# Graph stage of a four-stage block: steps of two banks, gathers of 64 rows, the division on the edges, sums in PSUM, the output projection last

## The chip, the cores and the metric

The kernel runs on all 8 cores of one Trainium2 chip, one image of the batch on each core, with no exchange between them. The metric is the device time in microseconds of the slowest core. Three runs of the kernel before took 832.4 us in the median (831.25 to 834.93).

## The reference

Four stages follow each other: a non-local block, a triangle block, a graph attention block, a Fourier block. Only the graph block is touched. Its input x has, for each image, rows of 17 joints (24 with 7 added zero joints) with 64 channels. Four layers work on alternating edge lists: 49 skeleton edges in layers 0 and 2, 120 Cayley edges in layers 1 and 3. With 8 heads of 8 channels, each does

```python
qkv = x @ w_qkv.T                    # per head: q (16), k (16), v1 (8), v2 (8)
z = softplus(q[src] + k[dst])
s = einsum(z, a)                     # one number per edge and head
s = exp(s - s.max(axis=edges))
sigma = 1e-10 + segment_sum(s, src)
attn = s / sigma[src]
agg = segment_sum(attn * v2[dst], src)
x = layer_norm(x + (1 - 0.8) * v1 + 0.8 * agg, g, b)
outs.append(x[joints])
```

and the end is `layer_norm(concatenate(outs) @ proj_w.T + proj_b)`, where outs begins with the input, so five parts of 64 channels go into the projection.

## The kernel before

`conv_sequence` (L2043) calls the four stages one after another. In `graph_stage` the nodes are kept in `X`, with 128 partitions that hold two halves of 64 rows, and for each of two streams k (STREAMS = 2) 14 tokens (T2) of 64 channels. The order of the work on each engine is written out by hand: each engine has its own program of instructions in sequence, and semaphores tell it how far the others are. A layer is two fronts (stream 0, stream 1) and two backs. The matmuls are fp32, and each shows as two records in the trace; a transpose shows as one.

A front goes in steps that fill one PSUM bank: five tokens of 2 x 49 columns (skeleton, 3 steps) or two tokens of 2 x 120 (Cayley, 7 steps). TensorE gathers the two ends of every edge with a 128-row matmul against a 0/1 matrix, two matmuls for each token, into the two halves of the partitions (L1319); VectorE copies the bank to SBUF (L1550, in `gathered`); TensorE multiplies by the q and k weights (L1331, `queries_keys`); ScalarE takes Abs (L1463), exp (L1458) and Ln (L1466) of it, and VectorE adds max(z, 0) (L1555, `softplus`). There are two gather banks and four banks for z (Z_BANKS), so that four steps can be under way. After the steps, TensorE turns the nodes (L1288, `turn`) so that channels are on partitions, ScalarE copies them (L1433) to `xT`; TensorE weighs z into scores (L1340, `scores`), VectorE takes the maximum off (L1561, L1563, `less_maxima`), ScalarE takes exp (L1450). Then seven projection matmuls with block-diagonal weights (L1372) give v1, the layer's part of the output projection, and v2 for two tokens each; VectorE adds the first two to X and to `acc` (L1587, in layer 0 L1589 and L1590), ScalarE copies the third (L1478).

A back turns the scores so that edges are on partitions (L1302, copied by L1441), sums them by source node (L1385), takes the reciprocal (L1663, L1666), gathers v2 by edge (L1394), multiplies by the scores (L1652, `messages`), sums the messages by node (L1401), multiplies by 1 / sum (L1658, `sums_out`), adds x (L1679) and goes on with the norm: mean (L1595, L1598, L1601, `norm_centre`), squares on ScalarE for stream 0 (L1492) and on POOL for stream 1 (L1518), variance (L1606, L1609, `norm_spread`), root on ScalarE (L1485, L1488) or POOL (L1522), scale (L1629, `norm_scaled`), gain and bias on POOL (L1519, L1524, `layer_norm_end`). With the bias done, x_new lets TensorE begin the next layer's front of that stream. The norm's end of stream 1 is put in the first steps of the next layer's front on VectorE.

The stage's end turns the last nodes, multiplies them with `wlast` (L1422), adds this to acc (L1695) and the bias (L1698), and takes the last norm (L1634, L1636). `graph_constants` (L1709) loads and clears the weights while the non-local stage runs; `laid_out` (L2071) arranges them on the host.

## Time and profile before

| what | value |
|---|---|
| three runs, median | 832.4 us (831.25 to 834.93) |
| profiled execution, its own time | 832.94 us |
| its span on the slowest core (core 2) | 831.2 us |
| spans of all cores | 820.7 to 831.2 us |
| mean granted TensorE clock, core 2 | 0.901 |
| busy, core 2 | TensorE 672.2, weight loads 350.5, VectorE 544.3, ScalarE 343.5, POOL 284.7 us |

One execution was taken by the hardware profiler on the slowest of the cores. In it the stages follow each other without overlap of note: the graph stage lies between 484.4 and 781.8 us, and the Fourier stage after it. PE is TensorE, PEld its weight loads (which overlap with it), DVE is VectorE, ACT ScalarE, POOL GpSimd. PEclk is the TensorE clock that was granted, as a share of full speed. `nodes` is X and acc, `tokens` is yn, gat_banks is PSUM.

### The profile page before, as it was taken

To read this page: it belongs to the slowest core of one execution; us is meant where nothing else is said; L and a number is where in the kernel's file an instruction comes from. 1 tells how busy PE (TensorE), PEld (TensorE's weight loads), DVE (VectorE), ACT (ScalarE), POOL (GpSimd) and SP (SyncE) were. 2 spreads that over 40 slices of the span, in tenths; PEclk is the share of its full clock that TensorE was granted. 3 is DMA by queue.
4 is the path that set the end of the run, shared out by engine and by line. 5 is a ranking of instruction groups with operands and counts; after the bars stand their busy time and mean duration, and the time that the engine had idled before them with its cause. 6 is when DMAs were issued, how large, how long until landed. Compare 5 with 4: busy or idle time off the path is not lost. (4 is left out here: it accounts for less than half of the span.)

```text
span 831.2 us, 15328 instructions; the slowest of 8 cores (820.7 to 831.2 us)
## 1 busy us (share of the span) xinstructions
PE 672.2 (81%) x6248; PEld 350.5 (42%) x6249; DVE 544.3 (65%) x881; ACT 343.5 (41%) x741; POOL 284.7 (34%) x188
## 2 busy tenths in 40 slices
PE   8999999999998887999684567788867768883375
PEld 4533433333236666676542443233334323333362
DVE  4746656656467677899928554865694586488625
ACT  3144444444545357666323334145414316622113
POOL 5065675576672004889900000140032051003200
PEclk9769999999998899999986877979999979997598
DMA  3300000000000000000000000000000000000001
GB/s 68 66 15 2 1 1 2 1 1 1 1 1 2 2 2 1 3 3 3 3 1 1 0 1 1 0 2 1 0 1 1 0 1 0 1 1 0 2 1 40
DMA packets 14494, 4.85 MB, mean 6 GB/s; under 512 B 12632, under 2 KB 14425, under 8 KB 14425
## 3 DMA queue, kind: packets, MB, share of 16 engines
q1 hardware_dynamic: 13981, 3.67, 2.3%
q8 instruction: 50, 0.82, 0.4%
q10 hardware_dynamic: 444, 0.21, 0.2%
q14 instruction: 19, 0.16, 0.1%
HBM read 3.07 MB, written 0.80 MB: 5 GB/s over the span
## 5 line engine op out<-in xcount | busy, mean ns | idle before, releaser
L388 DVE TENSOR_REDUCE nl_part<-nl_banks 112x1 f32<-112x448 f32 x196 | 111.6, 618 | 74.4 <-PE nl_banks L213 73.7
L453 POOL TENSOR_TENSOR nl_added<-nl_added,nl_probs 128x448 f32<-128x448 f32 x112 | 127.2, 1136 | 54.5 <-DVE nl_nmax_cols L402 26.0
L362 ACT ACTIVATE nl_probs<-nl_banks 128x448 f32<-128x448 f32 (+1 forms) x175 | 85.8, 541 | 96.1 <-PE nl_banks L263 95.9
L213 PE MATMUL nl_banks<-nl_phi,nl_theta 32*112 32x448 f32 x392 | 110.9, 601 | 1.5 <-DVE nl_part L388 1.5
L1519 POOL TENSOR_TENSOR nodes<-tokens,gat_rows 128x896 f32<-128x896 f32 x8 | 16.7, 2082 | 257.1 <-DVE tokens L1601 257.1
L254 PE MATMUL nl_banks<-nl_theta,nl_phi 32*128 32x448 f32 (+1 forms) x350 | 94.1, 595 | 0.0
L964 POOL TENSOR_TENSOR nodes<-tri_area,tri_v2s 128x1792 f32<-128x1792 f32 x20 | 79.8, 4027 | 16.4 <-ACT tri_area L802 9.4
L964 DVE TENSOR_TENSOR tri_area<-tri_area,tri_banks 128x1792 f32<-128x1792 f32 x36 | 71.2, 2014 | 3.5 <-ACT tri_banks L868 3.2
L1319 PE MATMUL gat_banks<-gat_gather,nodes 128*64 128x98 f32 (+1 forms) x448 | 48.5, 370 | 28.4 <-POOL nodes L1524 14.3
L1331 PE MATMUL gat_banks<-gat_xg,gat_wqk 128*128 128x480 f32 (+2 forms) x80 | 44.5, 646 | 11.4 <-DVE gat_xg L1550 11.4
L1319 PEld LDWEIGHTS gat_banks<-gat_gather,nodes 128*64 128x64 f32 x448 | 29.8, 168 | 56.2 <-issue 28.6
L275 PE MATMUL nl_banks<-nl_probs,nl_g 128*32 128x448 f32 (+1 forms) x350 | 48.1, 567 | 0.5
L254 PEld LDWEIGHTS nl_banks<-nl_theta,nl_phi 32*128 32x128 f32 (+1 forms) x350 | 29.8, 189 | 44.0 <-ACT nl_probs L362 30.8
L1555 DVE SCALAR_TENSOR_TENSOR gat_z<-gat_banks,gat_az 128x480 f32<-128x480 f32 (+2 forms) x40 | 26.0, 649 | 31.9 <-ACT gat_az L1466 31.9
L213 PEld LDWEIGHTS nl_banks<-nl_phi,nl_theta 32*112 32x112 f32 x392 | 36.0, 176 | 24.5 <-DVE nl_part L388 17.7
L745 PE MATMUL tri_banks<-tri_area,tri_v1s 128*16 128x112 f32 x1152 | 35.6, 265 | 12.8 <-DVE tri_area L964 12.8
L1463 ACT ACTIVATE gat_az<-gat_banks 128x480 f32<-128x480 f32 (+2 forms) x40 | 22.6, 565 | 55.4 <-PE gat_banks L1331 55.4
L802 ACT ACTIVATE tri_area<-tri_banks 64x224 f32<-64x224 f32 x98 | 34.3, 350 | 24.0 <-PE tri_banks L709 23.0
L1372 PE MATMUL gat_banks<-gat_wvp,gat_xT 128*128 128x384 f32 x112 | 41.7, 528 | 0.0
L263 PE MATMUL nl_banks<-nl_less,nl_ones_b 3*128 3x448 bf16 (+1 forms) x175 | 35.3, 362 | 0.7 <-ACT nl_less L334 0.7
L745 PEld LDWEIGHTS tri_banks<-tri_area,tri_v1s 128*16 128x16 f32 x1152 | 26.8, 98 | 21.6 <-issue 11.3
L673 PE MATMUL tri_banks<-tri_area,tri_v1s 32*64 32x224 f32 x448 | 29.8, 399 | 6.6 <-DVE tri_S L1005 2.5
(236 smaller groups left out, 1203.1 us busy)
## 6 DMA issues: line engine op xcount, KB each, us to landing
out_dram<-fft_Y SPq DMA_DIRECT2D x8, 98.0 KB
gat_wvp<-in_graph_wvp_dram SPq DMA_DIRECT2D x2, 192.0 KB
nl_x_in<-in_x_dram SPq DMA_DIRECT2D x1, 320.0 KB
nl_x_in<-in_x_dram SPq DMA_DIRECT2D x1, 304.0 KB
nl_x_in<-in_x_dram SPq DMA_DIRECT2D x2, 128.0 KB, 4.6
gat_wqk<-in_graph_wqk_dram SPq DMA_DIRECT2D x1, 256.0 KB
fft_tab<-in_dft_dram SPq DMA_DIRECT2D x1, 146.0 KB, 2.1
tri_wo<-in_L_conv_Wo_dram SPq DMA_DIRECT2D x8, 8.0 KB
```

Source lines behind the costliest of these rows:

```text
L213: mm = pe.matmul(bank[0:TT, 0:NQ], projected[THETA][r:r + D, q:q + TT], projected[PHI][r:r + D, kc * NQ:(kc + 1) * NQ], start=True, stop=True)
L254: pe.matmul(at_of(c, m), projected[PHI][r:r + D, m * P:m * P + KT[m]], projected[THETA][r:r + D, cols], start=True, stop=False)
L263: pe.matmul(at_of(c, m), ones_b[r:r + PIECES, 0:KT[m]], less[r:r + PIECES, c * NQ:(c + 1) * NQ], start=False, stop=True).then_inc(score_mm, 1)
L275: mm = pe.matmul(ps[32 * k:32 * k + D, Y_BANK, 0:NQ], g[0:KT[m], m, :], probs[0:KT[m], tile_of(c, m) % PROBS, :], start=(q == 0), stop=(m ...
L362: act.activation(probs[0:KT[m], i % PROBS, :], ps[0:KT[m], S_BANKS[i % 4], 0:NQ], ACT.Exp).then_inc(probs_ready, 1)
L388: dve.tensor_reduce(part[:, t, kc:kc + 1], ps[0:TT, BANK[n], 0:NQ], AX.X, ALU.max).then_inc(dve_out, 1)
L453: pool.tensor_tensor(to, probs[:, tile_of(c, 0) % PROBS, :] if m == 1 else to, probs[:, tile_of(c, m) % PROBS, :], ALU.add).then_inc(adds_ ...
L745: mm = pe.matmul(ps[32 * g:32 * g + 2 * DK, bank, 0:2 * per * W].rearrange("p (e x) -> p e x", e=2)[:, :, n * W:(n + 1) * W], v1s_[:, at:a ...
L964: return engine.tensor_tensor(buffer_of(p, u), e, v, ALU.mult)
L1319: mm = pe.matmul(ps[64 * d:64 * d + C, 2 + n % 2, m * 2 * E[l]:(m + 1) * 2 * E[l]], X[:, k, n * TJ[g] + m, :], gat[g][d][:, :], start=True ...
L1331: pe.matmul(ps[:, Z_BANKS[n % ZB], 0:cw(l, n)], wqk_[:, l, :], xg[:, n % 2, 0:cw(l, n)], start=True, stop=True).then_inc(z_mm, 1)
L1372: mm = pe.matmul(ps[:, Z_BANKS[j % ZB], 0:6 * C], xT[:, k, j, :], wvp_[:, l, :, :].rearrange("p t n -> p (t n)"), start=True, stop=True)
```

## The change

Steps are now of two banks: ten tokens (skeleton, 2 steps) or four (Cayley, 4 steps: 4, 4, 4 and 2). The two halves of 64 rows go to different banks, and a gather is four matmuls of 64 rows and 49 or 120 columns for each token, each into one quadrant. There is one pair of gather banks (GATHER_BANK 2 and 3) and two pairs for z (4 and 5, 0 and 1). Every instruction of VectorE and ScalarE in the front takes both banks at once. The node turns are put between the steps, into one bank (7), and all layers' turned nodes are kept (`xT` has a layer index). In Cayley layers the scores of stream 0 are turned within the front of stream 1 (`early_turn`).

After the fronts, `values` makes v2 alone (14 matmuls of 64 rows, 64 columns each, and two copies of 448 columns by ScalarE), and `own` makes x + 0.2 v1 with the identity added to the weights, directly into PSUM banks (Y_BANKS) onto which `sums` then adds the messages. 1 / sum is spread from nodes to edges by two matmuls (`spread_sigma`) and multiplied onto the scores (`attention`) before the messages; the products of L1658, the adds of L1587 and of L1679 are gone, and `norm_centre` reads PSUM. The output projection is not done by layers any more: at the end of the stage `projected` runs for the four kept inputs of the layers, after the last centring of each stream, and for the last nodes after their turn, all summed in PSUM. `acc` and `wlast` are gone, the projection's bias is added straight from PSUM. In the constants, two loads and two clears go, and the multiplication and addition that put the identity into the v1 weights come. The message buffer doubles (128 x 1792) with its clear.

```diff
+    TT = [2 * (512 // (2 * ES[l % 2])) for l in range(L)]
+    ND = [-(-T2 // TT[l]) for l in range(L)]
+    NS = [(n + 1) // 2 for n in ND]
+    CW = [TT[l] * E[l] for l in range(L)]
...
+    GATHER_BANK, SCORE_BANK, TURN_BANK = 2, 6, 7
+    Z_BANKS = (4, 0)
+    V2_BANKS, VALUE_BANKS, Y_BANKS = (4, 0), (2, 0), (4, 6)
+    ZR = 4
+    SPREAD = 128
+
...
+                    wait(xT_out, xt_base(l, k))
+                else:
+                    wait(cent, l * STREAMS)
+                for m in range(min(4, PAIRS - 4 * j)):
+                    pair = X[:, k, 2 * (4 * j + m):2 * (4 * j + m) + 2, :].rearrange("p t c -> p (t c)")
+                    mm = pe.transpose(ps[:, GATHER_BANK if l == L else TURN_BANK, m * P:(m + 1) * P], pair, ident[:, :])
+                mm.then_inc(turn_mm, 1)
 
             def turn_scores(l, k):
 
                 turned, sbase = before(NTURN, l, k), before(NS, l, k)
-                for j, (s_, t0, nt, nq) in enumerate(TURNS[l]):
...
+            def gather(l, k, d):
+
+                if k == 0 and d == 0:
+                    wait(msg_done, l * STREAMS * 2)
+                if d == 0 and l:
+                    wait(x_new, (l - 1) * STREAMS + k + 1)
+                wait(xg_out, before(ND, l, k) + d)
+                for m in range(nt(l, d)):
+                    for u in range(2):
+                        for end in range(2):
+                            mm = pe.matmul(ps[64 * end:64 * end + C, GATHER_BANK + u, m * E[l]:(m + 1) * E[l]], X[u_rows(u), k, d * TT[l] + m, :],
+                                           gat[l % 2][end][u_rows(u), u * E[l]:(u + 1) * E[l]], start=True, stop=True)
+                mm.then_inc(xg_mm, 1)
+
+            def queries_keys(l, k, d):
+
+                base = before(ND, l, k)
+                wait(xg_out, base + d + 1)
+                wait(z_done, base + d - 1)
+                if k == 0 and d < 2:
+                    wait(cent, (l - 1) * STREAMS + 1)
+                for u in range(2):
+                    mm = pe.matmul(ps[:, Z_BANKS[d % 2] + u, 0:cw(l, d)], wqk_[:, l, :], xg[:, d % 2, u, 0:cw(l, d)], start=True, stop=True)
+                mm.then_inc(z_mm, 1)
+
+            def scores(l, k, s_):
+
+                wait(z_done, before(ND, l, k) + min(2 * s_ + 2, ND[l]))
+                wait(s_sub, before(NS, l, k) + s_)
+                if k == 0 and s_ == 0:
+                    wait(cent, l * STREAMS)
+                for d in range(2 * s_, min(2 * s_ + 2, ND[l])):
+                    for u in range(2):
+                        r = 32 * (2 * (d % 2) + u)
+                        mm = pe.matmul(ps[r:r + 32, SCORE_BANK, 0:cw(l, d)], ablk[:, l, :], z[:, d % ZR, u, 0:cw(l, d)], start=True, stop=True)
+                mm.then_inc(s_mm, 1)
...
+                if k == 0:
+                    gather(l, 0, 0)
+                for d in range(ND[l]):
+                    if d + 1 < ND[l]:
+                        gather(l, k, d + 1)
+                    queries_keys(l, k, d)
+                    if d < NT_:
+                        turn(l, k, d)
+                    if k and early_turn(l) and d == ND[l] - 2:
+                        turn_scores(l, 0)
                 if l == 0 and k == 0:
...
+                for s_ in range(NS[l] - 1):
+                    scores(l, k, s_)
                 if k == 0:
-                    x_ready(l, 1)
-                    for n in range(2):
-                        gather(n, 1)
+                    gather(l, 1, 0)
                 else:
-                    turn_scores(l, 0)
+                    if not early_turn(l):
+                        turn_scores(l, 0)
+                    sigma(l, 0)
+                    spread_sigma(l, 0)
+                scores(l, k, NS[l] - 1)
+
+            def values(l, k):
+
...
+                wait(z_done, before(ND, l, 1) + ND[l])
+                for j in range(PAIRS):
+                    for g in range(2):
+                        mm = pe.matmul(ps[:, V2_BANKS[k] + g, j * C:(j + 1) * C], xT[u_rows(g), l, k, j, :], wvp_[u_rows(g), l, 2 * C:3 * C], start=True, stop=True)
+                mm.then_inc(v2_mm, 1)
...
+                    mm = pe.matmul(ps[0:E[l], VALUE_BANKS[g] + u, 0:NV], gat[l % 2][1][u_rows(u), u * E[l]:(u + 1) * E[l]], v2[u_rows(u), k, g, :, :], start=True, stop=True)
+                mm.then_inc(v2g_mm, 1)
+
+
+            def own(l, k):
+
+                if k:
+                    wait(scaled, l * STREAMS + 2)
+                else:
+                    wait(v2_out, l * STREAMS * 2 + 2)
+                for j in range(PAIRS):
+                    for g in range(2):
+                        pe.matmul(ps[:, Y_BANKS[k] + g, j * C:(j + 1) * C], xT[u_rows(g), l, k, j, :], wvp_[u_rows(g), l, 0:C], start=(j == 0), stop=False)
+
+            def sums(l, k, g):
+
+                wait(msg_done, (l * STREAMS + k) * 2 + g + 1)
+                for u in range(2):
+                    mm = pe.matmul(ps[u_rows(u), Y_BANKS[k] + g, 0:NV], scat[:, l % 2, :], msg[:, g, u, :, :], start=False, stop=True)
+                mm.then_inc(agg_mm, 1)
...
+                    values(l, k)
+                for g in range(2):
+                    values_by_edge(l, 0, g)
+                own(l, 0)
+                turn_scores(l, 1)
+                sigma(l, 1)
+                for g in range(2):
+                    sums(l, 0, g)
+                spread_sigma(l, 1)
+                for g in range(2):
+                    values_by_edge(l, 1, g)
+                own(l, 1)
+                for g in range(2):
+                    sums(l, 1, g)
+
+            def projected(k, l):
+
+                for j in range(PAIRS):
+                    for g in range(2):
+                        mm = pe.matmul(ps[:, Y_BANKS[k] + g, j * C:(j + 1) * C], xT[u_rows(g), l, k, j, :], wvp_[u_rows(g), l, C:2 * C], start=(l == 0 and j == 0), stop=(l == L and j == PAIRS - 1))
+                return mm
+
...
+                wait(cent, (L - 1) * STREAMS + k + 1)
+                for l in range(L):
+                    projected(k, l)
...
+                projected(k, L).then_inc(last_mm, 1)
...
+                base = before(ND, l, k)
+                for n in range(ND[l] + 1):
                     if n:
-                        t = az[:, (n - 1) % ZB, 0:cw(l, n - 1)]
+                        t = az[:, (n - 1) % 2, :, 0:cw(l, n - 1)]
                         act.wait_ge(az_done, base + n)
                         act.activation(t, t, ACT.Exp, scale=-1.0).then_inc(expz_done, 1)
-                    if n < NJ[l]:
+                    if k and n == 1:
+                        score_exp(l, 0, NS[l] - 1)
+                    if k and early_turn(l) and n == ND[l] - 1:
+                        scores_by_edge(l, 0)
+                    if n < ND[l]:
                         act.wait_ge(z_mm, base + n + 1)
-                        if n >= ZB:
-                            act.wait_ge(z_done, base + n - ZB + 1)
-                        act.activation(az[:, n % ZB, 0:cw(l, n)], ps[:, Z_BANKS[n % ZB], 0:cw(l, n)], ACT.Abs).then_inc(az_done, 1)
+                        if n >= 2:
+                            act.wait_ge(z_done, base + n - 1)
+                        act.activation(az[:, n % 2, :, 0:cw(l, n)], ps[:, Z_BANKS[n % 2]:Z_BANKS[n % 2] + 2, 0:cw(l, n)], ACT.Abs).then_inc(az_done, 1)
                     if n:
                         act.wait_ge(expz_done, base + n)
                         act.activation(t, t, ACT.Ln, bias=one[:, 0:1]).then_inc(lnz_done, 1)
...
+                    if 1 <= n <= NT_:
+                        nodes_by_channels(l, k, n - 1)
+                for s_ in range(NS[l] - 1):
+                    score_exp(l, k, s_)
...
+                def gathered(d):
+
+                    dve.wait_ge(xg_mm, base + d + 1)
+                    if d >= 2:
+                        dve.wait_ge(z_mm, base + d - 1)
+                    dve.tensor_copy(xg[:, d % 2, :, 0:cw(l, d)], ps[:, GATHER_BANK:GATHER_BANK + 2, 0:cw(l, d)]).then_inc(xg_out, 1)
+
+                def softplus(d):
+
+                    dve.wait_ge(lnz_done, base + d + 1)
+                    dve.scalar_tensor_tensor(z[:, d % ZR, :, 0:cw(l, d)], ps[:, Z_BANKS[d % 2]:Z_BANKS[d % 2] + 2, 0:cw(l, d)], 0.0, az[:, d % 2, :, 0:cw(l, d)], ALU.max, ALU.add).then_inc(z_done, 1)
+
+                for n in range(ND[l] + 2):
+                    if n < ND[l]:
+                        gathered(n)
+                    if k and n == 0:
+                        less_maxima(l, 0, NS[l] - 1)
+                    if l and k == 0 and n == 0:
+                        norm_spread(1, l * STREAMS - 1)
+                    if l and k == 0 and n == 1:
+                        norm_scaled(1, l * STREAMS - 1)
+                    if n == ND[l] + 1:
+                        for s_ in range(NS[l] - 1):
+                            less_maxima(l, k, s_)
+                    if n >= 2:
+                        softplus(n - 2)
+
+            def sigma_out(l, k):
+
+                lk = l * STREAMS + k
+                dve.wait_ge(sig_mm, lk + 1)
+                if lk:
+                    dve.wait_ge(rsg_mm, lk)
+                step(dve.tensor_scalar(rs[:, :], ps[:, TURN_BANK, 0:T2 * HEADS], 1e-10, None, ALU.add))
+                dve.reciprocal(rs[:, :], rs[:, :]).then_inc(sig_done, 1)
+
+            def attention(l, k):
+
+                dve.wait_ge(rsg_mm, l * STREAMS + k + 1)
+                s_ = sT[0:E[l], k, :, :, :, :].rearrange("p g u t h -> p (g u t h)")
+                dve.tensor_tensor(s_, ps[0:E[l], TURN_BANK, SPREAD:SPREAD + 2 * T2 * HEADS], s_, ALU.mult).then_inc(scaled, 1)
+
+            def messages(l, k, g):
+
+                lk = l * STREAMS + k
+                dve.wait_ge(v2g_mm, 2 * lk + g + 1)
+                dve.wait_ge(scaled, lk + 1)
...
+            def norm_centre(k, n):
+
+                last = n >= LK
+                if not last:
+                    dve.wait_ge(agg_mm, 2 * n + 2)
+
+                by_t = lambda t: t.rearrange("p (i g) c -> p g i c", g=2)
+                src = by_t(y[:, :, :]) if last else ps[:, Y_BANKS[k]:Y_BANKS[k] + 2, 0:NV].rearrange("p g (i c) -> p g i c", c=C)
+                stats = lambda m: stat[:, k, m, :].rearrange("p (i g) -> p g i", g=2)
+                step(dve.tensor_reduce(stats(0), src, AX.X, ALU.add))
+                step(dve.tensor_scalar(stat[:, k, 1, :], stat[:, k, 0, :], -1.0 / C, None, ALU.mult))
+                dve.tensor_tensor(by_t(yn[:, k, :, :]), src, stats(1).unsqueeze(3).broadcast_to([P, 2, IT, C]), ALU.add).then_inc(cent, 1)
```

The back's order on VectorE is now written out for both streams: `sigma_out(0)`, `attention(0)`, `less_maxima(1)`, `messages(0)` twice, `sigma_out(1)`, `norm_centre(0)`, `attention(1)`, `messages(1)` twice, `norm_spread(0)`, `norm_scaled(0)`, `norm_centre(1)`.

## Rows read from the trace of the kernel before

**Rows 1.** Busy time by stage (windows); columns: from:to, length, busy (records) by engine, PEclk
```profile
484.40:541.60 57.20, 44.09 (x240) 22.31 (x240) 34.48 (x73) 20.51 (x48) 4.16 (x2) 0.86 0.00 1
541.60:616.00 74.40, 59.42 (x266) 24.61 (x266) 50.49 (x84) 33.37 (x71) 12.56 (x6) 0.94 0.00 1
616.00:675.80 59.80, 41.73 (x238) 21.73 (x238) 38.28 (x64) 19.12 (x47) 12.56 (x6) 0.90 0.00 1
675.80:751.30 75.50, 61.61 (x266) 25.09 (x266) 50.72 (x84) 33.49 (x71) 12.56 (x6) 0.90 0.00 1
751.30:781.80 30.50, 7.38 (x42) 6.61 (x42) 25.14 (x38) 5.98 (x13) 4.17 (x2) 0.62 0.00 0
```

**Rows 2.** Timeline of a step, layer 1 (start us, us, engine, line, what, xcount)
```profile
577.56 1.07 PE L1331 MATMUL gat_banks<-gat_xg,gat_wqk 128*128 128x480 f32 x2
...
577.90 0.66 DVE L1555 SCALAR_TENSOR_TENSOR gat_z<-gat_banks,gat_az 128x480 f32<-128x480 f32 x1 [1.52 <-ACT gat_az L1466]
...
578.57 1.03 PE L1319 MATMUL gat_banks<-gat_gather,nodes 128*64 128x240 f32 x8
578.67 0.57 ACT L1463 ACTIVATE gat_az<-gat_banks 128x480 f32<-128x480 f32 x1 [0.32 <-PE gat_banks L1331]
579.14 0.69 ACT L1466 ACTIVATE gat_az<-gat_az,gat_one 128x480 f32<-128x480 f32 x1
...
579.53 0.67 PE L1331 MATMUL gat_banks<-gat_xg,gat_wqk 128*128 128x480 f32 x1
```

**Rows 3.** Groups by line and shape, layer 1: xcount, busy us, mean ns, idle before
```profile
L1372 PE MATMUL gat_banks<-gat_wvp,gat_xT 128*128 128x384 f32 x28 | 9.6, 493 | 0.0
...
L1550 DVE COPY gat_xg<-gat_banks 128x480 f32<-128x480 f32 x14 | 8.9, 650 | 2.5 <-PE gat_banks L1319 2.5
...
L1601 DVE TENSOR_TENSOR tokens<-gat_y,gat_stat 128x896 f32<-128x896 f32 x2 | 2.2, 1091 | 0.1
...
L1492 ACT ACTIVATE gat_sq<-tokens 128x896 f32<-128x896 f32 x1 | 0.9, 950 | 2.3 <-DVE tokens L1601 2.3
```

**Rows 4.** Timeline, the projection of stream 0 in layer 1
```profile
567.60 4.78 PE L1372 MATMUL gat_banks<-gat_wvp,gat_xT 128*128 128x384 f32 x14
```

**Rows 5.** Timeline, the part by edges of layer 1
```profile
596.98 0.41 PE L1385 MATMUL gat_banks<-gat_sT,gat_scatter 128*64 128x112 f32 x4
...
597.75 0.85 DVE L1666 RECIPROCAL gat_rs<-gat_rs 128x112 f32<-128x112 f32 x1
...
598.97 1.16 DVE L1652 TENSOR_TENSOR gat_msg<-gat_banks,gat_sT 120x448 f32<-120x448 f32 x2 [0.38 <-PE gat_banks L1394]
...
603.60 1.09 DVE L1679 TENSOR_TENSOR gat_y<-gat_y,nodes 128x896 f32<-128x896 f32 x1
...
614.40 2.53 DVE L1679 TENSOR_TENSOR gat_y<-gat_y,nodes 128x896 f32<-128x896 f32 x1
```

**Rows 6.** Timeline of TensorE in other stages, runs of short records
```profile
267.01 0.69 PE L664 MATMUL tri_banks<-tri_wide,nodes 64*64 64x64 f32 x12
...
457.88 3.34 PE L795 MATMUL tri_banks<-tri_w,tri_S 128*128 128x64 f32 x28 [0.56 <-ACT tri_S L944]
...
812.37 3.08 PE L1936 MATMUL fft_banks<-fft_tab,fft_turned 128*29 128x112 f32 x109 [0.91 <-ACT fft_turned L1997]
```

**Rows 7.** TensorE by stretch: from:to, length, busy (records), PEclk, DMA share, GB/s
```profile
541.60:550.00 8.40, 7.68 (x27) 0.50 0.01 2
625.40:629.20 3.80, 0.03 (x1) 1.00 0.00 0
629.20:632.60 3.40, 2.89 (x36) 0.50 0.00 0
```

**Rows 8.** Groups by line and shape, layer 2
```profile
L1319 PE MATMUL gat_banks<-gat_gather,nodes 128*64 128x98 f32 x112 | 8.4, 327 | 7.6 <-POOL nodes L1524 7.6
```

**Rows 9.** Timeline, the end of the stage
```profile
758.37 3.36 PE L1422 MATMUL gat_banks<-gat_wlast,gat_xT 128*128 128x128 f32 x14 [5.98 <-ACT gat_xT L1433]
...
763.57 1.83 PE L1422 MATMUL gat_banks<-gat_wlast,gat_xT 128*128 128x128 f32 x14 [0.74 <-ACT gat_xT L1433]
```

More of the change, by code:

```diff
@@ L1496, in _ @@
                     front(l, k)
+                if not early_turn(l):
+                    scores_by_edge(l, 0)
+                for k in range(STREAMS):
+                    values_out(l, k)
+                score_exp(l, 1, NS[l] - 1)
                 scores_by_edge(l, 1)
@@ L1685, in _ @@
                     front(l, k)
-                for k in range(STREAMS):
-                    back(l, k)
+                sigma_out(l, 0)
+                attention(l, 0)
+                less_maxima(l, 1, NS[l] - 1)
+                for g in range(2):
+                    messages(l, 0, g)
+                sigma_out(l, 1)
+                norm_centre(0, l * STREAMS)
+                attention(l, 1)
+                for g in range(2):
+                    messages(l, 1, g)
+                norm_spread(0, l * STREAMS)
+                norm_scaled(0, l * STREAMS)
+                norm_centre(1, l * STREAMS + 1)
             norm_spread(1, LK - 1)
```

412 lines of the change are left out of this document (114 added, 298 removed).

## The prediction

> **What bounds the kernel now.** I read the busy time by stage first [rows 1]. The graph stage is the five stretches from 484.4 to 781.8 us: 297.4 us of the span of 831.2, in which lie layer 0 (skeleton edges, from the triangle stage), layer 1 (Cayley), layer 2 (skeleton), layer 3 (Cayley) and the end (last nodes, last norm). TensorE is busy for 44.1, 59.4, 41.7 and 61.6 us of the four layers: the longest of all engines, but with 13 to 18 us without it in each, and in the end it does almost nothing. Its granted clock is 0.86 to 0.94 in the layers and 0.62 at the end.
>
> Then the timeline of one step of a Cayley layer [rows 2]. From one q and k product to the next it is 1.97 us for two tokens: the product (two passes), then 8 gather records, with TensorE going on without a break. ScalarE's Abs and Ln (0.57, 0.69) and VectorE's copy and softplus (0.65 [rows 3], 0.66) fit into the step. So the front of a Cayley layer is bound by TensorE. After each front come the 7 projection matmuls, 14 records in 4.78 us [rows 4] (twice a layer, 28 records [rows 3]), with VectorE's adds and ScalarE's copies behind them; after both fronts the part by edges, a chain that goes back and forth between TensorE and VectorE: the sums of scores 0.41, the reciprocal 0.85, two message products 1.16, the sums, y + x, the norm [rows 5]. y + x takes 1.09 alone and 2.53 where POOL adds the bias of the other stream [rows 5].
>
> Third the clock: after TensorE stood nearly still for 3.8 us (625.4 to 629.2) the next 3.4 us were granted half, and the start of layer 1, too, ran at half for 8.4 us while TensorE was busy for 7.68 [rows 7].
>
> **The parts, at full clock.**
>
> Steps of two banks. ScalarE's and VectorE's instructions over 960 columns: the 896-column forms took 0.95 and 1.09 [rows 3], so by columns 1.02 (ScalarE's Abs; 1.05 for Ln) and 1.17, against twice 0.57 and 0.69 [rows 2] and 0.65 [rows 3]. A two-bank step saves ScalarE some 0.6 us and VectorE 0.3. But only two pairs of banks hold z, where before four single banks did. The product of step d+2 waits for softplus of step d, and that stands behind Ln of d, which on ScalarE is behind Abs of d+1. So a loop forms: softplus 1.17, handoff 0.25, product 1.84 (four records of 480 columns at 0.4 each, and 0.24 till the last is out, from the pair's 1.07 with its overlap in [rows 2]), Abs 1.02, Ln 1.05, handoffs 0.1: 5.4 us, and I take 5.8 where a copy of turned nodes or a gather is in the way. That is for four tokens; before it was 2 x 1.97 = 3.9. Below, 5.4 is the end; above, 6.4 (Abs and Ln at twice their one-bank time).
>
> A Cayley front: 5.4 us to the first product, 3 x 5.8, then 1.9 for the last Ln and softplus, so 24.7; stream 1 has its first gather done ahead and takes 24.5: 49.2 for both. Before, 14 steps x 1.97 and two projections of 4.78 make 37, with the start, the turns and the scores to it: most of what leaves TensorE is given back by the loop.
>
> Gathers of 64 rows. Four quadrants for each token, 120 or 49 columns each, two records each. In Cayley the four can go side by side: four tokens in 0.82 against 2 x 1.03 [rows 2], but off the loop, so nothing. In skeleton layers, bound by the nearest rows: 12 records of a 64x64 tile took 0.69, 58 ns each [rows 6], so 116 ns for a token if quadrants of different rows overlap, 28 ns for each of 8 records, so 224, if records merely follow each other (109 narrow records in 3.08 us [rows 6]); before, four records of 98 columns, 41 ns each at 2.4 GHz, so 163 (the 8.4 us of the 112 records [rows 8], 300 for a token, hold a start at half clock). I take 116: both skeleton fronts of a layer save 28 x 0.05 = 1.4 us.
>
> That rule of columns has a limit, which the Trainium skill gives: its page "TensorEngine Tiling (Array Packing)", section "Instruction Overhead", says that each matmul has about 60 cycles of overhead and that no tiling factor should be taken from a dimension that is already small. By it 49 columns would cost some 25 ns a record (an estimate from that page). No row here has a 49-column record.
>
> 1 / sum on the edges, and messages. Removed: two products on the sums, 448 columns and so 0.58 each as the messages, and y + x (1.09 or 2.53 [rows 5]) for each stream. Added: the spread of 1 / sum (two matmuls of 112 columns, 0.41 as the sums of scores [rows 5]), one VectorE product over 224 columns (under the 0.58 of one over 448 [rows 5]; I take 0.35), and two handoffs of 0.3: +1.4 on a chain that loses 1.2 + 1.1 or 2.5. Behind the spread of stream 0, TensorE's queue holds the scores of stream 1, and behind the multiplication VectorE's holds the maxima of stream 1; both wait some 2.9 us after the last softplus.
>
> Values and own. v1 with the identity (14 matmuls, 28 records) and v2 (28) for each stream take the place of one 14-record projection. 28 records of 128x64 weights took 3.34 us [rows 6], 119 ns each, weights bound. Here the weights are of 64 rows, in turn upper and lower half; the 58 ns of the 64x64 tile [rows 6] speak for loads that run side by side, so 28 x 56 ns + 0.24 = 1.8 us; at 119 it would be 3.3. Both values, one own and half of the other are on the path: between 0 and +1.5 x 3 = 4.5 us a layer, 18 in all. I take 0, since the halves' load can be issued ahead.
>
> Cayley back, summed from 49.2: reciprocal to 50.4, spread 51.3, scores 52.1, values with copies 55.4, values by edge 57.7, own and turned scores 62.2, sums 64.4, centre 66.9, own(1) and its messages 69.5 to 71, spread and scale of stream 0 73.1, POOL's bias 75.2. So 75.2 at full clock against 74.4 and 75.5 [rows 1], clock losses included there. A skeleton layer, by the same back with fronts of 11.4 and 11.6: 53.9 against 59.8; layer 0, that starts cold, 56.5 against 57.2.
>
> The end. The output's projection is now 28 records for each of four layers, 112 x 56 ns = 6.3 us for each stream, before the last turn. The first lies under norm work of stream 1, the second does not: last product of stream 0 at 12.8 against 10.4 after 751.3 [rows 9], of stream 1 at 16.8 against 14.1; VectorE's chain hides 1.5 of it, so +1.1 (at 119 ns a record +8). Removed there: adds to acc. The two loads and two clears that go, and three constant operations that come, lie in the nonlocal stage, whose work hides them: 0, and without that cover at most 1.09 for each [rows 3]. The message clear doubles, beside layer 0's first gathers: 0 to +1.1, one pass over 896 columns; taken 0, since nothing reads it before the layer's end.
>
> **The clock.** Every stage begins with the wait for nodes as before, so its start is at half as in [rows 7]: gathers and products of the first two steps double, +3 a layer, +2 in layer 0. Inside Cayley fronts TensorE works 3.3 of 5.8 us (1.84 + 0.82 + 0.6) and stands for 2.5, nearer to the 3.8 us of [rows 7] than any pause of today's loop. At half the loop would be 7.3, +1.5 for each of eight steps: between 0 and +12 a layer. I take +2, one stretch of 3.4 us in each front.
>
> **Sum against the profiled execution** (832.94 us, span 831.2; the median is 832.4, 0.5 less): layer 0 +1.3; layer 1 80.2 - 74.4 = +5.8; layer 2 56.9 - 59.8 = -2.9; layer 3 +4.7; end +1.1. In all +10.0, so 843.
>
> **Rivals.**
> 1. The clock holds, and the two-bank form pays. For it: TensorE's pause of 2.5 us is shorter than the one of [rows 7], and y + x with its 2.53 is gone. Against it: the loop. Then the layers are 75.2, 53.9, 56.5: -5.2, 828; if also own and both values are hidden (3 x 1.8 of each layer's path, half of it), 4 x 2.7 less: 817. I give 822. It decides from a loop of under 5.2 us. This is the other side.
> 2. The issue of records binds: 224 ns for each skeleton token, 28 tokens x 0.108 = +3.0 a layer, two layers +6: 849. For it: short records; against: the 0.69 us row. The rule of the Trainium skill's page named above would do the same: by its 25 ns a record, +2.4 a layer and 848.
> 3. Half-row weights load one after the other (119 ns): +18 and +7 at the end, 868. Against it stand the 58 ns.
> 4. No net change: the projections that leave pay for the loop exactly, 832.
>
> **Numbers.** Forecast 0.38, rival 1 0.36, rival 2 0.08, rival 3 0.04, rival 4 0.14. Half a per cent, 4.2 us, is about what a measurement of this kernel can tell from no change. Faster 0.36, same 0.14, slower 0.50. The forecast's own range is 837 to 856 (clock +0 to +4 in each front, own and values half exposed); the one for 8 in 10 reaches to rival 1: 814 to 858.
>
> **What would show it.** Right: q and k products 5.4 to 5.8 us apart in Cayley fronts, each waiting for softplus; stage lengths near 58, 80, 57, 80 and 32; half-clock stretches within the fronts. Wrong: products under 5 us apart, granted clock above 0.95 in the layers (rival 1), gathers of ten skeleton tokens over 2 us (rival 2), 28 own records over 3 us (rival 3).

## The result, and the profile after

The changed kernel takes 858.8 us in the median of five runs (856.4 to 867.0), the kernel before, run beside it, 834.9 us: a ratio of 1.0318 with a 95% interval of 1.0254 to 1.0383, so 3.2% slower. I had forecast slower, but with 843 us; the time lies just above the end of the wide range (814 to 858 us).

The windows by stage of the changed kernel, on its slowest core, from the first gather to the end of POOL's bias and so on, with the columns of [rows 1]:

```profile
482.80:545.60 62.80, 45.25 (x452) 27.49 (x452) 26.00 (x35) 18.18 (x42) 4.15 (x2) 0.72 0.00 1
545.60:629.60 84.00, 60.54 (x478) 35.69 (x479) 39.60 (x50) 29.89 (x55) 12.56 (x6) 0.74 0.00 1
629.60:691.80 62.20, 44.41 (x450) 27.68 (x450) 27.38 (x37) 16.87 (x41) 12.55 (x6) 0.71 0.00 1
691.80:774.20 82.40, 61.18 (x558) 37.66 (x558) 39.80 (x49) 29.90 (x55) 12.57 (x6) 0.79 0.00 1
774.20:807.20 33.00, 15.96 (x220) 14.52 (x218) 20.78 (x31) 6.31 (x13) 4.16 (x2) 0.71 0.00 0
```

The graph stage is 324.4 us where it was 297.4 [rows 1]; the loss of 25.8 us between the two profiled spans (857.0 and 831.2; the profiled execution itself took 858.8) is all in it. All five stretches grew: by 5.6, 9.6, 2.4, 6.9 and 2.5 us. In the layers VectorE's work fell (39.6 us in layer 1 where it was 50.5), ScalarE's fell by 2 to 4 us, TensorE's busy time hardly moved. But TensorE's granted clock fell from 0.94, 0.90 and 0.90 in layers 1 to 3 to 0.74, 0.71 and 0.79.

The timeline of TensorE in the front of stream 1 of layer 1 shows how. It answers to [rows 2]:

```profile
577.83 1.05 PE L1325 MATMUL gat_banks<-gat_gather,nodes 64*64 64x120 f32 x32
578.81 1.88 PE L1337 MATMUL gat_banks<-gat_xg,gat_wqk 128*128 128x480 f32 x4
583.22 0.90 PE L1282 MATMUL gat_banks<-ident,nodes 128*128 128x128 f32 x3 [2.53 <-ACT gat_xT L1464]
584.05 1.08 PE L1325 MATMUL gat_banks<-gat_gather,nodes 64*64 64x120 f32 x16
585.06 2.60 PE L1337 MATMUL gat_banks<-gat_xg,gat_wqk 128*128 128x480 f32 x4
590.17 1.08 PE L1297 MATMUL gat_banks<-ident,gat_se 128*120 128x128 f32 x4 [2.51 <-ACT gat_xT L1464]
```

and ScalarE in the same stretch:

```profile
580.72 0.97 ACT L1497 ACTIVATE gat_az<-gat_banks 128x960 f32<-128x960 f32 x1 [0.72 <-PE gat_banks L1337]
581.59 1.09 ACT L1500 ACTIVATE gat_az<-gat_az,gat_one 128x960 f32<-128x960 f32 x1
582.58 0.59 ACT L1464 ACTIVATE gat_xT<-gat_banks 128x512 f32<-128x512 f32 x1
583.05 1.00 ACT L1488 ACTIVATE gat_az<-gat_az 128x960 f32<-128x960 f32 x1
587.70 0.97 ACT L1497 ACTIVATE gat_az<-gat_banks 128x960 f32<-128x960 f32 x1 [3.63 <-PE gat_banks L1337]
588.56 1.09 ACT L1500 ACTIVATE gat_az<-gat_az,gat_one 128x960 f32<-128x960 f32 x1
```

From Abs (L1497) to Abs it is 7.0 us for four tokens, where [rows 2] had 2 x 1.97. Ln (L1500) of one step stands behind Abs of the next: at 587.70 the Abs begins, and only after it comes the Ln on which softplus and the next free banks wait. Meanwhile TensorE stands for 2.5 us twice; the product takes 1.88 us before the first pause and 2.60 after it. The clock by stretch on TensorE (columns as in [rows 7], 0.50 is half clock, 1.2 GHz; the stretches between those shown were granted full clock):

```profile
572.90:583.10 10.20, 7.08 (x84) 1.00 0.01 2
583.10:586.50 3.40, 3.28 (x21) 0.51 0.00 0
590.00:596.80 6.80, 5.98 (x24) 0.50 0.00 0
600.20:613.90 13.70, 13.60 (x94) 0.50 0.01 1
```

The last of them is the part by edges: 13.7 us at half clock in which TensorE had matmuls throughout (13.60 us busy), so that their longer times fall on the path. It begins at the end of another pause. After the sums of scores TensorE waits 3.39 us for VectorE's reciprocal before it can spread 1 / sum to the edges (L1312); the 56 records that make v2 (L1384) then take 6.24 us:

```profile
600.30 1.14 PE L1312 MATMUL gat_banks<-gat_rs,gat_gather 128*120 128x112 f32 x4 [3.39 <-DVE gat_rs L1632]
603.12 6.24 PE L1384 MATMUL gat_banks<-gat_wvp,gat_xT 64*128 64x64 f32 x56
```

### The profile page after: what moved, and what is told of

Its sections match the earlier page's. It is cut to its first block and busy times, and to the rows that moved or that the text cites. A ratio compares the mean times of both kernels' runs of the same rounds, so it can differ in the third digit from the quotient of the medians.

```text
span 857.0 us, 17219 instructions; the slowest of 8 cores (842.6 to 857.0 us)
## 1 busy us (share of the span) xinstructions
PE 683.7 (80%) x7348; PEld 393.1 (46%) x7349; DVE 499.4 (58%) x745; ACT 331.8 (39%) x697; POOL 282.9 (33%) x186
## 5 line engine op out<-in xcount | busy, mean ns | idle before, releaser
L453 POOL TENSOR_TENSOR nl_added<-nl_added,nl_probs 128x448 f32<-128x448 f32 x112 | 127.1, 1135 | 51.9 <-DVE nl_nmax_cols L402 25.1
L1608 DVE SCALAR_TENSOR_TENSOR gat_z<-gat_banks,gat_az 128x960 f32<-128x960 f32 (+3 forms) x24 | 23.5, 978 | 64.0 <-ACT gat_az L1500 64.0
L1325 PE MATMUL gat_banks<-gat_gather,nodes 64*64 64x49 f32 (+1 forms) x896 | 34.3, 318 | 32.5 <-PEq L511 14.1
L1337 PE MATMUL gat_banks<-gat_xg,gat_wqk 128*128 128x480 f32 (+3 forms) x96 | 49.4, 650 | 6.7 <-DVE gat_z L1608 6.7
L1497 ACT ACTIVATE gat_az<-gat_banks 128x960 f32<-128x960 f32 (+3 forms) x24 | 19.8, 826 | 87.2 <-PE gat_banks L1337 87.2
L1325 PEld LDWEIGHTS gat_banks<-gat_gather,nodes 64*64 64x64 f32 x896 | 28.4, 194 | 47.5 <-issue 35.9
L275 PE MATMUL nl_banks<-nl_probs,nl_g 128*32 128x448 f32 (+1 forms) x350 | 47.5, 560 | 0.5
L263 PE MATMUL nl_banks<-nl_less,nl_ones_b 3*128 3x448 bf16 (+1 forms) x175 | 34.9, 357 | 0.7 <-ACT nl_less L334 0.7
L709 PE MATMUL tri_banks<-ident,tri_S 128*64 128x128 f32 x224 | 32.7, 283 | 2.3 <-ACT tri_S L849 2.3
```

The lines of the kernel that those rows point to most:

```text
L263: pe.matmul(at_of(c, m), ones_b[r:r + PIECES, 0:KT[m]], less[r:r + PIECES, c * NQ:(c + 1) * NQ], start=False, stop=True).then_inc(score_mm, 1)
L275: mm = pe.matmul(ps[32 * k:32 * k + D, Y_BANK, 0:NQ], g[0:KT[m], m, :], probs[0:KT[m], tile_of(c, m) % PROBS, :], start=(q == 0), stop=(m ...
L453: pool.tensor_tensor(to, probs[:, tile_of(c, 0) % PROBS, :] if m == 1 else to, probs[:, tile_of(c, m) % PROBS, :], ALU.add).then_inc(adds_ ...
L1325: mm = pe.matmul(ps[64 * end:64 * end + C, GATHER_BANK + u, m * E[l]:(m + 1) * E[l]], X[u_rows(u), k, d * TT[l] + m, :], gat[l % 2][end][u ...
L1337: mm = pe.matmul(ps[:, Z_BANKS[d % 2] + u, 0:cw(l, d)], wqk_[:, l, :], xg[:, d % 2, u, 0:cw(l, d)], start=True, stop=True)
```

## The experiments

Twelve kernels were run beside the kernel before, in three groups of four, each group on one chip; a ratio is to the kernel before on the same chip, while the layers of different groups come from different chips. "Layers" is the sum of the four layers, each the median over the eight cores' traces of the time between the ends of POOL's bias of stream 0; "half" is how much of it the records show at half clock, likewise.

| kernel | ratio to before, 95% | layers 0 / 1 / 2 / 3, us | layers | half |
|---|---|---|---|---|
| before | 1 | 54.3 / 75.3 / 63.8 / 75.7 | 269.1 | 52.6 |
| the changed kernel | 1.0318 (1.0254 to 1.0383) | 59.3 / 81.1 / 61.1 / 82.4 | 283.9 | 137.0 |
| e2_order | 1.0030 (0.9987 to 1.0073) | 59.3 / 73.1 / 62.2 / 72.1 | 266.7 | 113.2 |
| e1_fill | 1.0052 (0.9992 to 1.0112) | 59.6 / 75.4 / 56.3 / 75.8 | 267.1 | 30.2 |
| e3_turns | 1.0581 (1.0446 to 1.0715) | 62.2 / 86.0 / 64.0 / 88.7 | 300.9 | 157.6 |
| e4_rows128 | 1.0440 (1.0339 to 1.0541) | 60.1 / 86.8 / 62.1 / 85.3 | 294.3 | 109.7 |
| e8_order_fill | 0.9915 (0.9862 to 0.9968) | 58.2 / 69.4 / 58.3 / 70.8 | 256.7 | 21.7 |
| b2_fill | 0.9982 (0.9941 to 1.0024) | 55.5 / 73.7 / 63.0 / 73.7 | 265.9 | 17.5 |
| e7_nospread_fill | 1.0006 (0.9952 to 1.0060) | 57.3 / 74.2 / 55.6 / 74.2 | 261.3 | 28.5 |
| e9_rows128_fill | 1.0146 (1.0068 to 1.0224) | 61.2 / 79.9 / 57.8 / 78.8 | 277.7 | 21.7 |
| v1_order_lean | 0.9726 (0.9632 to 0.9820) | 59.1 / 64.3 / 57.1 / 64.3 | 244.8 | 43.6 |
| v2_order_lean_tail | 0.9748 (0.9623 to 0.9872) | 58.2 / 64.7 / 56.1 / 64.0 | 243.0 | 38.1 |
| e10_lean | 0.9898 (0.9834 to 0.9962) | 58.1 / 72.8 / 54.8 / 71.7 | 257.4 | 41.4 |
| b3_lean | 1.0013 (0.9963 to 1.0064) | 54.3 / 75.3 / 63.9 / 73.7 | 267.2 | 35.1 |

**ScalarE's order.** The loop of the front on ScalarE, in short (n counts the steps); the copies of turned nodes and one exp of the scores move with it.

```diff
-    if n < ND[l]:  Abs(n)
-    if n:          Ln(n - 1)
+    Abs(n); Exp(n); Ln(n)
```

> Only the order of ScalarE's three functions in the front is changed: Abs, exp, Ln of one step, then Abs of the next, where the changed kernel puts Abs of the next step ahead of Ln of this one. Theory A (the loop over the two pairs of z banks closes once a step only because Ln(d) stands behind Abs(d+1), which waits for softplus(d-1)): the loop then closes once in two steps, softplus to softplus falls from 5.0 to 7.0 us to 3.3 to 4.0 us in Cayley fronts, 8 steps a layer x some 2 us = 12 to 18 us less in each Cayley layer, little in skeleton layers: 824 to 838 us for the kernel instead of 858.8. Theory B (the loss is the granted clock alone, the order doesn't matter): softplus stays over 5 us apart, change within 4 us: 855 to 863.

The ratio fell from 1.032 to 1.003, by some 24 us; the Cayley layers lost 8.0 and 10.3 us, the skeleton layers nothing (layer 2 took 1.1 more). Softplus (the rows L1605 on VectorE, layer 1, stream 0) to softplus is 3.4 to 3.7 us:

```profile
559.32 1.16 DVE L1605 SCALAR_TENSOR_TENSOR gat_z<-gat_banks,gat_az 128x960 f32<-128x960 f32 x1
...
562.97 1.16 DVE L1605 SCALAR_TENSOR_TENSOR gat_z<-gat_banks,gat_az 128x960 f32<-128x960 f32 x1 [1.31 <-ACT gat_az L1495]
566.37 1.16 DVE L1605 SCALAR_TENSOR_TENSOR gat_z<-gat_banks,gat_az 128x960 f32<-128x960 f32 x1 [2.24 <-ACT gat_az L1495]
```

So theory A holds for the mechanism: two pairs of banks are enough, if Ln does not wait for a product that itself waits for the softplus before. In size it fell short: 18 us over the two Cayley layers where 24 to 36 were expected. I had counted eight loops a layer, but a front of four steps has only three intervals between its softpluses, and the third does not shrink (2.33 us in stream 0 of both kernels); that leaves four. The time at half clock stayed at 113 us of the four layers.

**Idle work for TensorE.**

```diff
+            def fill(n, bank):
+                for _ in range(n):
+                    pe.matmul(ps[:, bank, 0:240], ident[:, :], gat[1][0][:, :], start=True, stop=True)
...
+                if j and l < L:
+                    fill(8, SCORE_BANK)
                 if j:
                     wait(xT_out, xt_base(l, k) + j)
```

(and 6 before the early turn of scores, 9 before the spread, 16 at the end of layers 0 to 2, into banks that nobody uses at that point; ahead of the 9, TensorE also waits for the softplus that frees their bank).

> The changed kernel with idle work for TensorE put into its waits: matmuls of 240 columns whose results nobody reads, 8 before the second turn of nodes in each front, 6 before the early turn of scores, 9 before the spread of 1 / sum and 16 at the end of a layer (0.2 us each at full clock). Theory B (the half clock that follows TensorE's idle stretches is what the slower layers cost): the time at half clock in the four layers falls from about 137 us to under 70, the layers shorten by 0.3 us for each of those us, 838 us (832 to 846). Theory A alone (the loop, whatever the clock): 858 to 866, since work is added and the loop is as long.

The ratio is 1.005: more work, and some 22 us less. The time at half clock fell to 30 us, the layers by 16.8 us, 0.16 for each us at half where 0.3 was expected. The added matmuls and the added wait can only delay what stands behind them in TensorE's queue, so the gain comes from the clock. Theory B holds too: the two theories were not rivals. The trace of e8_order_fill showed that each of these matmuls takes 0.41 us, not 0.2 as I had reckoned (8 of them are 16 records, 3.40 us, and the turn comes only behind them):

```profile
547.53 3.40 PE L1273 MATMUL gat_banks<-gat_gather,ident 128*128 128x240 f32 x16
550.77 0.49 PE L1289 MATMUL gat_banks<-ident,nodes 128*128 128x128 f32 x3
```

so part of the gain was given back. With 3, 3, 5 and 8 of them instead:

> The changed kernel's own order with idle work of the right size (3, 3, 5 and 8 matmuls where e1_fill had 8, 6, 9 and 16), to have the clock's share without the delays of too much of it: if the clock's share of the loss is what e1_fill showed or more, Cayley layers at 74 to 77 us, skeleton layers at 55 to 58, ratio 0.990 to 1.005. If so little work leaves the half-clock stretches in the fronts: Cayley layers at 78 to 82, ratio 1.010 to 1.020.

0.990, with Cayley layers of 72.8 and 71.7 us, a little less than expected: with most of its clock back, and ScalarE's order untouched, the change is about 1% faster than the kernel before. The windows by stage, on the slowest core:

```profile
491.30:548.30 57.00, 45.67 (x490) 29.99 (x490) 25.88 (x35) 18.13 (x42) 4.15 (x2) 0.87 0.00 1
548.30:620.20 71.90, 55.98 (x522) 34.97 (x522) 39.66 (x50) 29.80 (x55) 12.59 (x7) 0.95 0.00 1
620.20:676.90 56.70, 44.57 (x488) 29.28 (x488) 28.11 (x38) 16.84 (x41) 12.57 (x6) 0.88 0.01 1
676.90:749.50 72.60, 57.64 (x584) 36.73 (x586) 39.74 (x50) 29.81 (x55) 12.56 (x6) 0.93 0.01 1
749.50:781.00 31.50, 14.51 (x220) 13.24 (x218) 20.78 (x32) 6.31 (x13) 4.17 (x2) 0.76 0.00 1
```

In all 289.7 us against 324.4: 34.7 us between the slowest cores (26.5 us of layers between the medians of the cores) is what the clock gave back, with the time of the idle work in it and 41.4 us of the layers still at half. Most of it came back in the part by edges. In layer 1 the same 105 records, from the spread of stream 0 to the end of its `own` product, took 14.40 us in the changed kernel (first line) and 8.50 us here (second line, clock 1.00), the 56 records of v2 3.34 us instead of 6.24:

```profile
600.30:614.70 14.40, 14.40 (x105) 0.53 0.01 1
596.80:605.30 8.50, 8.13 (x105) 1.00 0.01 2
598.31 3.34 PE L1394 MATMUL gat_banks<-gat_wvp,gat_xT 64*128 64x64 f32 x56
```

Over the four layers this stretch takes 53.9 us in the changed kernel, 46.0 of it at half, and 34.9 us in e10_lean, 1.1 at half (medians over the cores): 19.0 us of the 26.5.

**The same in the kernel before**, to see whether idle work gains in any kernel.

```diff
+                if k:
+                    fill(7, 6)
                 for n in range(2 * NG):
                     sums(n)
+                if k and l < L - 1:
+                    fill(16, 0)
```

(b2_fill; in b3_lean 3 and 8 in their place.)

> The kernel before with such idle work: 16 matmuls of 240 columns at the end of each layer and 7 between the values and the sums of stream 1. It has some 75 us at half clock in the graph stage, against 156 in the changed kernel. Theory B: the first steps of each layer run at full clock, 2 to 3 us less in each of three layers, 6 to 9 us in all, ratio 0.988 to 0.993. If the clock cost the kernel before nothing: the added work shows, ratio 1.000 to 1.004.

> The kernel before with idle work of the right size (8 at the end of a layer, 3 before the sums of stream 1; b2_fill had 16 and 7, 6.6 us at the end of a layer, which is longer than the wait that they were to fill). Theory B: 6 to 9 us less than the kernel before, ratio 0.988 to 0.993. If its clock costs it little: 0.997 to 1.003.

It does not: 0.998 and 1.001, though the time at half clock fell from 52.6 to 17.5 and 35.1 us. With 16 and 7 matmuls the Cayley layers became 1.6 and 2.0 us shorter and layer 0 1.2 us longer; with 8 and 3 only layer 3 changed by more than 0.1 us. The forecast of 6 to 9 us was wrong. The kernel before has its half-clock time mostly in the fronts, nearly half of it in the first 10 us of a layer (24 of 52.5 us on core 2); its part by edges, from the sums of scores to the last sums of messages, has at most 7 us in the four layers, where the changed kernel has 46. That 35 us less in the fronts gave only 3.2 us of layers while 45 us less in the part by edges of the changed kernel gave 19 fits a price that is paid where TensorE works without a break; no run separates this from the time that the idle work itself takes.

**Both causes at once.** The order of e2_order, with the idle work of e1_fill (e8_order_fill), with less of it (v1_order_lean), and with some behind the last projection as well (v2_order_lean_tail); the lines against e8_order_fill, with comments added:

```diff
-                    fill(8, SCORE_BANK)         # before the second turn
-                        fill(6, SCORE_BANK)     # before the early turn of scores
-                    fill(9, Z_BANKS[0])
+                    fill(5, Z_BANKS[0])
...
-                    fill(16, VALUE_BANKS[1])
+                    fill(8, VALUE_BANKS[1])
...
                 projected(k, L).then_inc(last_mm, 1)
+            fill(26, SCORE_BANK - 4)
```

> Both at once: ScalarE's order of e2_order and the idle work of e1_fill. If the loop (A) and the half clock (B) are two causes that add: Cayley layers at 66 to 69 us (81 to 84 in the changed kernel, 72 to 73 with the order alone, 74 to 77 with the idle work alone), skeleton layers at 55 to 60, so 20 us under the kernel before, ratio 0.970 to 0.985. If both took away the same thing (each only filled the same idle time): no better than either alone, ratio 0.995 to 1.006.

> ScalarE's order of e2_order, with less idle work than e8_order_fill, whose trace shows that a matmul of 240 columns takes 0.41 us, twice what I had reckoned, so that the idle work itself stood ahead of the turns and of the next layer's gathers: now none in the steps, 5 before the spread (2.0 us) and 8 at the end of a layer (3.3 us). Expected if A and B add and the rest of e8's loss was the idle work: Cayley layers 65 to 68 us (69.4 in e8), layer 0 and layer 2 at 55 to 58, 810 to 818 us where before is 835, ratio 0.970 to 0.982. If the steps need the idle work for the clock: Cayley layers at 70 to 73 again, ratio 0.985 to 0.995.

> v1_order_lean with 26 more such matmuls (some 10 us) behind the last projection, while VectorE and ScalarE work on the last norm and TensorE waits for the Fourier stage, which in every run so far began at half clock. Expected: the Fourier stage's first stretch at full clock, 2 to 4 us less than v1 (ratio lower by 0.003 to 0.005). If that start does not hang on the clock: the same as v1 within 1 us.

e8_order_fill came to 0.9915, better than the order or the same idle work alone, but not the 0.985 expected; as v1_order_lean with less of it shows, its idle work was too long. v1_order_lean came to 0.9726, with an interval of 0.9632 to 0.9820: faster than both kernels. Its windows, slowest core:

```profile
488.00:546.10 58.10, 44.31 (x478) 28.66 (x478) 25.84 (x35) 18.57 (x42) 4.13 (x2) 0.85 0.01 1
546.10:610.80 64.70, 50.91 (x504) 30.53 (x504) 39.55 (x50) 30.77 (x55) 12.59 (x7) 0.97 0.00 1
610.80:666.90 56.10, 41.57 (x476) 27.23 (x476) 28.05 (x38) 17.28 (x41) 12.58 (x7) 0.88 0.00 1
666.90:730.90 64.00, 51.67 (x568) 32.49 (x568) 39.73 (x50) 30.56 (x55) 12.57 (x6) 0.97 0.00 1
730.90:763.90 33.00, 15.94 (x220) 14.50 (x216) 20.77 (x31) 6.31 (x13) 4.17 (x2) 0.71 0.00 1
```

Cayley layers of 64 to 65 us at 0.97, with idle work only before the spread and at the layer's end: once the loop is short, the Cayley fronts hold the clock nearly by themselves (3.4 us at half in each of these layers; the skeleton layers of this core still have 17.6 and 13.7). The layers' gains are 17.2 us (order), 26.5 us (idle work, e10_lean) and 39.1 us (both), of the 283.9: nearly a sum, because they lie in different parts. The four layers by part, in us, medians over the cores, with the time at half in brackets:

| kernel | start of the layer to the spread of stream 0 | from there to the end of its `own` product | the rest |
|---|---|---|---|
| the changed kernel | 169.7 (90.8) | 53.9 (46.0) | 60.5 |
| e2_order | 151.6 (62.8) | 54.6 (47.5) | 60.5 |
| e10_lean | 161.9 (40.4) | 34.9 (1.1) | 60.5 |
| v1_order_lean | 149.6 (42.9) | 34.7 (0.7) | 60.5 |

The idle work behind the last projection gave nothing that can be told (0.9748 and 0.9726, with intervals of 0.01 to each side; the Fourier stage took 49.9 us in the median instead of 50.0). It did not try what it was meant to try: on the slowest core it ended 3.52 us before the Fourier stage's first matmul, and the clock fell to half 0.5 us into the stage. What that start costs stays open.

```profile
764.99 8.96 PE L1927 MATMUL fft_banks<-fft_tab,tokens 56*32 56x58 f32 x256 [3.52 <-PEq L1225]
765.50:768.90 3.40, 3.40 (x78) 0.50 0.04 7
```

**Turns behind the fronts.**

```diff
-                    if d < NT_:
-                        turn(l, k, d)
...
+                for j in range(NT_):
+                    turn(l, k, j)
-        early_turn = lambda l: ND[l] > 2
+        early_turn = lambda l: False
```

> The turns of the nodes (and in Cayley layers those of the scores of stream 0) are taken out of the steps and put behind the last product of each front, as the kernel before has them. Theory C (in the steps the turn waits for ScalarE's copy of the one before, in the trace 1.1 to 1.9 us after the banks for the next product are free, and the product queues behind it): 2 x 1.1 and 1 x 1.9 us less in a Cayley layer's fronts, but two turns of 0.6 us with their copies come behind each front: -2 to +2 a layer, 852 to 866 us. If the turns were hidden in the steps for nothing: +2 to +3 a layer, 867 to 871.

1.058, worse than the changed kernel by 2.5%, where I expected no more than 1.5%. The layers grew by 17 us and the half-clock time by 21 us. Turns within the steps were right. I take it that without them the steps are emptier still, so that the clock falls more, and that their work comes on top; how much is due to each is not shown.

**Gathers of 128 rows.** The arguments of the matmul alone are shown.

```diff
-  X[u_rows(u), k, d * TT[l] + m, :], gat[l % 2][end][u_rows(u), u * E[l]:(u + 1) * E[l]]
+  X[:, k, d * TT[l] + m, :], gat[l % 2][end][:, u * E[l]:(u + 1) * E[l]]
```

> The gathers take 128 rows again (two matmuls for each half of the edges instead of four quadrants, the same two banks): twice TensorE's time in the gathers, 28 x 0.12 us in a skeleton layer and 28 x 0.2 us in a Cayley layer and stream pair. Theory A (gathers lie beside the loop): only the first gather of each layer is exposed, 0.4 to 0.8 us at each, so +2 to +5 in all: 859 to 865. Theory B: TensorE is busier in the fronts, less time at half clock, so faster by up to 6 us: 852 to 858. Rival (gathers on the path, the 64 rows are worth their 2 x): +10 to +18, 869 to 877.

> e1_fill with the gathers of 128 rows of e4_rows128, to have their price at full clock. If the 5 us that e4_rows128 lost in each Cayley layer are TensorE's own time on the path (the gather stands ahead of the product that follows it in the queue): +2 to +5 us in each Cayley layer and +1 in each skeleton layer over e1_fill, ratio 1.011 to 1.018. If they were the clock: within 3 us of e1_fill, ratio 1.002 to 1.008.

1.044 at the changed kernel's clock and 1.0146 with idle work, where e1_fill has 1.005: the layers are 10.4 and 10.6 us longer. With the clock mostly full the price is still there, so it is TensorE's own time on the path, as the last expectation of e4_rows128 and the first of e9_rows128_fill had it; theory A's "beside the loop" was wrong for the gathers. That the two prices are equal says no more than that: e4_rows128 also had 27 us less at half clock (109.7), which theory B foresaw, and was slower all the same, while by time alone the intervals of e9_rows128_fill and e1_fill overlap. The 64-row gathers gained some 3 to 6 us in a Cayley layer and 1 to 2 in a skeleton layer. In TensorE's queue gather(d+1) stands ahead of product d, so it was never off the loop.

**Without the division on the edges.**

```diff
-                    spread_sigma(l, 0)
...
-                spread_sigma(l, 1)
...
-                dve.tensor_tensor(s_, ps[0:E[l], TURN_BANK, SPREAD:SPREAD + 2 * T2 * HEADS], s_, ALU.mult).then_inc(scaled, 1)
+                dve.tensor_copy(smax[:, 0, 0, 0:1], one[:, 0:1]).then_inc(scaled, 1)
```

> e1_fill without the two matmuls that spread 1 / sum to the edges and without VectorE's product with it: the messages are not divided, so the output is of another function; the reciprocal itself stays. Theory: spread, handoffs and product are on the path by edges for each stream, 1.4 us each as in the sum of the prediction, so 2.5 to 3.5 us less a layer, 10 to 14 us less than e1_fill (ratio 0.988 to 0.994 to the kernel before). Rival: beside TensorE's other work, under 3 us in all (ratio 1.000 to 1.006).

1.0006 against 1.0052 for e1_fill, 5.8 us of layers, 1.5 us each: half of what I expected, and with overlapping intervals no more than a hint. The ratio lies where the rival had it, the layers' gain between the two.

## Why the prediction was wrong

The direction was right, and so were the loop and the sum of the terms at full clock. The clock's term was too small, and for the part by edges it stood at nothing.

- **The loop.** Foretold 5.4 us, 5.8 with something in the way, 7.3 at half clock. From softplus to softplus the trace of layer 1 shows 7.0 and 4.9 us in stream 0, 7.0 and 6.5 in stream 1; in e10_lean, with the clock mostly restored, 5.5 and 4.1 to 4.9. That Ln stands behind the next Abs was in the sum. I took that order as given, and did not see that it alone made the loop: changing it takes 17 us from the layers.
- **Full clock.** My layers were 56.5, 75.2, 53.9 and 75.2, in sum 260.8; with the clock mostly restored e10_lean shows 58.1, 72.8, 54.8 and 71.7, in sum 257.4. That it comes so near is in part luck, since 41 us at half and the idle work's own time are still in it. The own product of 28 records took 1.78 us (foretold 1.8), the 224 records of the projections 12.72 us (12.6), the end 31.5 us (31.6). Rival 3 is out.
- **The clock, the step that failed.** "Between 0 and +12 a layer. I take +2", with +3 for the start, so 2, 5, 3 and 5, or 15 us in all. The runs give at least 26.5 us for the median core and 34.7, the end included, between the slowest cores. Two things were missed. I let only the Cayley fronts lose the clock after their start, and the part by edges not at all, without a reason: this is the larger miss, 19.0 of the 26.5 us, at half for 46.0 us of the four layers. The sum even had the wait that comes before it in the Cayley layers ("some 2.9 us after the last softplus"; 3.39 in the trace of layer 1), but drew nothing from it for the clock. And I took "one stretch of 3.4 us in each front" where layer 1 has 43 us at half on the slowest core, of 84. The range suffered from the same choice: halfway between my own two ends, +6 for each Cayley layer, the sum would have been 851, and its upper end past 859. The upper end of 856, too, holds only if +4 is counted once for each Cayley layer (843 + 4 + 9); counted in each front, as the text has it, it is 864.
- **Rival 1** (the clock holds) named the condition on which the outcome turned, and nearly the right price: it gave 817 to 828, with 822 taken, and e10_lean's 0.990 of 832.9 is 824. The condition failed.
- **Rival 2 and the Trainium skill's rule.** Ten skeleton tokens' gathers, 80 records, took 1.38 us at full clock, 17 ns a record (timeline of TensorE in layer 2 on another core):

```profile
630.56 1.38 PE L1325 MATMUL gat_banks<-gat_gather,nodes 64*64 64x49 f32 x80
```

  My 116 ns a token give 1.16 and the time till the last is out. By the page of the Trainium skill "TensorEngine Tiling (Array Packing)", section "Instruction Overhead", it would have been an estimated 25 ns a record, 2.0 us; the measurement decides for quadrants that overlap.
- **Gathers off the loop, "so nothing"**: wrong, as e4_rows128 and e9_rows128_fill show, by about 10 us that the change did gain. How much of it the sum at full clock already held, with its loop of 5.8 us where a gather is in the way, can't be told.

The layer that was foretold to gain, layer 2, shrank on the median core (63.8 to 61.1) and grew on the slowest ones, 59.8 to 62.2: the cores of one run differ in where their half-clock stretches fall, and by up to 4 us a layer, with the same program.

## What to carry to other kernels

When a change makes TensorE's work in a pipeline smaller without making the pipeline shorter, reckon what the pauses do to its clock in everything that follows, not only in the step with the pause; here it was the largest term, and most of it was paid in the stretch behind the pauses in which TensorE works without a break. With fewer, larger buffers, look at the order of instructions on the other engines: one that waits for the next step, put ahead of one that this step needs, closes a loop each step that two buffers would close every second step. To tell the clock from the waits, put idle matmuls into the waits: if the kernel gets faster by more work, it was the clock. If it does not, the clock may still cost something: the idle work may be too long (e8_order_fill) or stand where little is paid (b2_fill).

## What the runs showed of the hardware that I had not expected

- Pauses of 2.5 us could be enough: TensorE was granted half from 583.1 on, at the end of a pause of 2.53 us, while in [rows 7] it had been 3.8. On that core the clock fell during or within 0.6 us of five of the six pauses of 2.5 us in the Cayley fronts; after that of 728.40, 2.53 us long, it did not. The Trainium skill, "TensorE: Matmul & The Clock Gate", section "A second HAM failure mode: psum-queue depth-cycling", tells of a kernel that cycles through PSUM banks and whose short pauses make the clock swing; the trace here agrees, with 137 us of 283.9 at half, and adds the price.
- Matmuls without a break did not bring the clock back at once: it stayed at half for 13.7 us in which TensorE was busy for 13.60 (600.2 to 613.9). In e10_lean the same 105 records ran at full clock from end to end (1.00).
- The cores of one run fall into a few patterns of half-clock stretches, each with its own layer times: layer 0 of the changed kernel took 59.3 us on five cores, with 25.1 us at half, and 62.7 on three, with 35.5.
- Time at half clock has no fixed price: 35 us less of it in the kernel before gave no gain that can be told (0.998), 45 us less in the changed kernel's part by edges gave 19 us.
